# Column sums per tile inside the periods, and reordered top layers, in a recommendation tower on one core

## The chip, the cores and the metric

The kernel runs on one core of one Trainium2 chip. The metric is device time in microseconds, the median of several executions; one more execution is recorded by the hardware profiler. Engines: TensorE (PE; its weight loads are PEld), VectorE (DVE), ScalarE (ACT), GpSimd (POOL), SyncE (SP, which issues DMAs here).

## What is computed

1024 samples, 32 embedding tables of width 32, two layers of a compressed interaction network (CIN), then a three-layer perceptron, all in float32:

```python
e = stack([tbl_f[ids[:, f]] for f in range(32)], axis=1)         # 1024 x 32 x 32 (fields, d)
prev, outs = e, []
for W in (filter_0, filter_1):                                   # to 128 columns each
    z = einsum('bhd,bmd->bhmd', e, prev).reshape(b, h * m, d)
    prev = relu(einsum('bpd,pn->bnd', z, W[0]))
    outs.append(prev)
s = sum(concatenate(outs, axis=1), axis=-1)                      # 1024 x 256, summed over d
h = concatenate([s, dense_ctx], axis=1)                          # 1024 x 272
h = relu(h @ W_top1 + b_top1)                                    # 512
h = relu(h @ W_top2 + b_top2)                                    # 256
y = h @ W_top3                                                   # 1
```

The sums over d of layer 1 and of layer 2 are what the code calls z1 and z2, the "column sums" below.

## The kernel before, in words

The batch is cut into 8 tiles of 128 samples. One step handles one tile and one of the 32 values of d; four steps are a period (GROUPS = 64 periods, 8 per tile, numbered from 0).

Layer 2 of a step is 8 banks (slots) of 512 columns. TensorE fills each with three matmuls (`g_bank`, L735 to L737: high parts, and the two cross terms of high and low parts of float32 numbers). The banks rotate through a ring of six PSUM banks g_ps0 to g_ps5: a bank is filled again only when the engine that reads it has released it. `OWNER = "SVASVASV"` says who scales each slot by the embedding value: S slots go through ScalarE (`scale_out`, L429) to GpSimd (L330, L336), two steps ahead; V slots are scaled and added on DVE (`scale_and_add`, L559, four instructions); A slots are scaled in place by ScalarE (L438) and added by DVE (`add_scaled`, L567). Two more PSUM banks exist: c_ps, where layer 1 of the next period is made by chunks of matmuls (L713, L720), and xt_ps, for transposes.

Everything is written out in program order, one program per engine. `period(g)` runs over 32 slots (4 steps of 8), and tables place the other work at slots: `add_sum1` adds layer 1 of a period, after the ReLU, into sum1 of its tile; `join` folds the layer-2 results of the period before in three stages (L573, L577, L586) and adds them into sum2. These accumulators still have 512 columns, four partial sums for 128 columns. `sum_z1` and `sum_z2` (L596, L591) reduce the four.

Before the change those reductions are made only at the end, in the last period (period 63) for the first four tiles and some of layer 2, and after it for the rest. The top layers work on two halves of 512 samples. Each half needs z1 and z2 of four tiles; z2 has first to be transposed (`transpose_z2`, L744). Each input is split into a high part (`input_high`, ACT, L447) and a low part (`input_low`, DVE, L602). Layer one of a half is four output blocks o, each of seven matmuls (L799 for the dense features, then three for z1 and three for z2, L804 to L806). ScalarE makes h1 twice for each block (L510, L511), DVE the low part (L695). Layer two has two output blocks of 12 matmuls per half (L816 to L818), then ScalarE's h2 (L516), then the output rows (L824, L520). All four blocks of layer one, of both halves, use g_ps0 to g_ps3, and the first of them waits for every bank of layer 2:

```python
elif o == 0:
    pe.wait_ge(added, ALL_STEPS * ACC_OPS)
```

Of the kernel before, what the change touches and what calls it, by code (L numbers as in the profile page):

```python
# [7 lines left out]
ALU = mybir.AluOpType  # L8
# [66 lines left out]
Z2_SLOT, Z1_SLOT, Z2_T_SLOT = [3, 22], 6, 14  # L75
IN1_SLOT, IN2_SLOT = (10, 12), (18, 20)
# [18 lines left out]
def dlrm_tower(nc, ids, dense, tables, w_top1, b_top1, w_top2, b_top2, w_top3, w0_a, w0_b, w1,  # L95
               x_rows, out):
    ctx = ExitStack()
    with ctx:
# [6 lines left out]
        def sem(name):  # L105
# [10 lines left out]
        in_hi_a = sb("in_hi_a", [P, 2, HALF], F32R)  # L116
        in_lo_a = sb("in_lo_a", [P, 2, HALF], F32R)
# [11 lines left out]
        sum1 = sb("sum1", [P, TILES, COLS])  # L129
        sum2 = sb("sum2", [P, TILES, STEPS * N2])  # L130
# [17 lines left out]
        z1 = z[:, 1, 0:2, :].rearrange("p a n -> p (a n)")  # L148
        z2 = z[:, 1, 2:4, :].rearrange("p a (t n) -> p (a t) n", n=N2)
# [245 lines left out]
        def _(act):  # L395
# [45 lines left out]
            def input_high(a, layer):  # L441
                if layer == 0:
                    act.wait_ge(z1_ready, a + 1)
                else:
                    act.wait_ge(z2_t, a + 1)
                src = (z1[:, a * HALF:(a + 1) * HALF], xt_ps[:, :])[layer]
                act.activation(in_hi[a][:, layer, :], src, ACT.Copy).then_inc(in_hi_ready, 1)  # L447

            def period(g):
                last = g == GROUPS - 1  # L450
                for s in range(SLOTS):
# [10 lines left out]
                    if last and s == IN2_SLOT[0]:  # L462
                        input_high(0, 1)
                    if last and s == IN1_SLOT[0]:
                        input_high(0, 0)
# [38 lines left out]
            input_high(1, 0)  # L504
            for a in range(2):
                if a:
                    input_high(1, 1)
                for o in range(HID1 // P):
                    act.wait_ge(m1_done, a * (HID1 // P) + o + 1)
                    act.activation(h1[a][:, o, :], g_ps[o][:, :], ACT.Relu, bias=bt1[:, o:o + 1]).then_inc(h1_ready, 1)  # L510
                    act.activation(h1_hi[a][:, o, :], g_ps[o][:, :], ACT.Relu, bias=bt1[:, o:o + 1])\  # L511
                        .then_inc(h1_ready, 1)
            for a in range(2):
                for o in range(HID2 // P):
                    act.wait_ge(m2_done, a * (HID2 // P) + o + 1)
                    act.activation(h2[a][:, o, :], g_ps[HID1 // P + o][:, :], ACT.Relu, bias=bt2[:, o:o + 1])\  # L516
# [6 lines left out]
        def _(dve):  # L523
# [13 lines left out]
            def add_sum1(g):  # L537
                total = sum1[:, g // PER_TILE, :]
# [30 lines left out]
            def join(g, stage):  # L569
# [35 lines left out]
            def period(g):  # L605
                last = g == GROUPS - 1
                for s in range(SLOTS):
# [253 lines left out]
```

## Time and profile before

| | |
|---|---|
| median of 3 runs | 1781.24 us (1780.3 to 1783.62) |
| profiled execution | 1782.76 us, its span 1781.0 us |
| PE, DVE, ACT, POOL busy | 96%, 87%, 83%, 77% of the span |
| mean granted clock of TensorE | 0.993 of 2.4 GHz |
| last bank of layer 2 on TensorE | starts at 1737.30 us |
| first matmul of the top layers | starts at 1746.52 us |

All times within a trace are microseconds from the start of the span. The engines are all busy for most of the span, so the shares say little; what matters is who waits for whom in a stretch, and for how long. PE's busy time counts overlapping matmuls, so the distance from one start to the next is the better measure of its pace.

### The profile page before, as it was taken

The page shows a single profiled execution, that of the slowest core. Times are in us where ns is not written, and L with a number is a line of the kernel's source. Part 1 is how long each engine was busy: PE and PEld are TensorE (multiplying, and loading weights), DVE is VectorE, ACT ScalarE, POOL GpSimd, SP SyncE. Part 2 cuts the span into 40 slices and gives each one's busy share as a digit, 9 for nine tenths or more (in the row PEclk, how much of TensorE's full clock was granted, in tenths as well). Part 3 has the DMA queues.
Part 4 walks back from the last instruction along what each step waited for, and adds up shares of the span by engine and source line. Part 5 has one row for each costly group of instructions (what it writes and reads, how often), then busy time and mean ns, then how long its engine had stood idle before and what let it go on. Part 6 is the DMA issues. An engine that isn't in the chain of part 4 may idle for free.

```text
span 1781.0 us, 27137 instructions
## 1 busy us (share of the span) xinstructions
PE 1706.3 (96%) x6935; PEld 1294.4 (73%) x6935; DVE 1544.7 (87%) x4013; ACT 1482.6 (83%) x5364; POOL 1372.0 (77%) x1091
## 2 busy tenths in 40 slices
PE   0799999999999999999999999999999999999987
PEld 0577777777777777777777777777777777777765
DVE  2489898998999899899988989899998889989895
ACT  1588888888888888888888888888988888888873
POOL 7499967988688976999679986899769996666630
PEclk9999999999999999999999999999999999999988
DMA  4222221121122211222212211222122121111100
GB/s 101 76 71 62 65 73 62 60 76 64 60 68 70 64 64 72 65 63 70 69 61 66 76 63 60 69 76 62 61 72 67 58 72 67 57 65 72 38 1 1
DMA packets 78480, 113.18 MB, mean 64 GB/s; under 512 B 8802, under 2 KB 30626, under 8 KB 78323
## 3 DMA queue, kind: packets, MB, share of 16 engines
q1 hardware_dynamic: 70131, 107.23, 17.0%
q0 software_dynamic: 8192, 4.21, 2.4%
q8 instruction: 55, 0.90, 0.2%
q14 instruction: 102, 0.84, 0.1%
HBM read 103.16 MB, written 8.26 MB: 63 GB/s over the span
## 4 chain that ended last, share of the span: by engine, by line
PE 79%; DVE 7%; POOL 6%; issue 4%; ACT 4%; DMA 0%; DVEq 0%; POOLq 0%; ACTq 0%
PE g_ps L735 22%; PE g_ps L736 22%; PE g_ps L737 22%; PE c_ps L720 11%; DVE run L559 4%; POOL emb L322 3%; DVE run L567 2%; ACT scaled L429 2%; ACT g_ps L438 1%; POOL z L343 1%; POOL scaled L336 1%; POOL scaled L330 1%; PE c_ps L713 1%; POOL z_far L348 0%; PE xt_ps L705 0%
## 5 line engine op out<-in xcount | busy, mean ns | idle before, releaser
L735 PE MATMUL g_ps<-w_hi,p_hi 128*128 128x512 f32 x2048 | 913.8, 446 | 12.6 <-DVE run L559 5.0
L429 ACT ACTIVATE scaled<-g_ps,emb 128x128 f32<-128x128 f32 x3072 | 886.6, 416 | 46.6 <-PE g_ps L737 45.6
L737 PE MATMUL g_ps<-w_hi,p_lo 128*128 128x512 f32 x2048 | 804.1, 393 | 0.0
L736 PE MATMUL g_ps<-w_lo,p_hi 128*128 128x512 f32 x2048 | 803.6, 392 | 0.0
L438 ACT ACTIVATE g_ps<-g_ps,emb 128x128 f32<-128x128 f32 x2048 | 590.0, 385 | 168.8 <-PE g_ps L737 168.5
L559 DVE SCALAR_TENSOR_TENSOR run<-g_ps,emb,run 128x128 f32<-128x128 f32 x2048 | 575.9, 343 | 58.2 <-PE g_ps L737 20.7
L735 PEld LDWEIGHTS g_ps<-w_hi,p_hi 128*128 128x128 f32 x2048 | 385.9, 188 | 171.1 <-issue 59.5
L336 POOL TENSOR_TENSOR scaled<-scaled 128x512 f32<-128x512 f32 x256 | 345.0, 1348 | 190.9 <-ACT scaled L429 171.7
L736 PEld LDWEIGHTS g_ps<-w_lo,p_hi 128*128 128x128 f32 x2048 | 386.0, 188 | 130.8 <-issue 60.6
L567 DVE TENSOR_TENSOR run<-g_ps,run 128x512 f32<-128x512 f32 x512 | 352.2, 688 | 109.1 <-ACT g_ps L438 87.8
L737 PEld LDWEIGHTS g_ps<-w_hi,p_lo 128*128 128x128 f32 x2048 | 385.4, 188 | 84.3
L330 POOL TENSOR_TENSOR scaled<-scaled 128x512 f32<-128x512 f32 x256 | 337.3, 1317 | 91.5 <-ACT scaled L429 89.1
L343 POOL TENSOR_TENSOR z<-x_here,z 128x512 f32<-128x512 f32 x252 | 339.8, 1349 | 14.2 <-DMA z<-x_rows 12.4
L322 POOL DMA_INDIRECT emb<-tbl,ids_sb x256 | 276.0, 1078 | 61.2 <-issue 44.2
L559 DVE SCALAR_TENSOR_TENSOR run<-g_ps,emb,scaled 128x128 f32<-128x128 f32 x1024 | 285.5, 340 | 7.6 <-POOL scaled L336 5.7
L720 PE MATMUL c_ps<-z,w_sum 128*128 128x512 f32 x512 | 261.4, 592 | 3.5 <-POOL z L343 3.5
L720 PEld LDWEIGHTS c_ps<-z,w_sum 128*128 128x128 f32 x512 | 96.4, 189 | 25.1 <-issue 4.8
L573 DVE TENSOR_TENSOR run<-run 128x1024 f32<-128x1024 f32 x64 | 91.2, 1424 | 0.0
L348 POOL TENSOR_TENSOR z_far<-x_here,z_far 96x512 f32<-96x512 f32 x63 | 84.4, 1340 | 0.0
L577 DVE TENSOR_TENSOR run<-run 128x512 f32<-128x512 f32 x64 | 72.4, 1132 | 0.0
L528 DVE TENSOR_TENSOR z_far<-z_far 32x512 fp32r<-32x512 f32 x64 | 57.6, 900 | 2.0
L417 ACT ACTIVATE z_far<-z_far 96x512 fp32r<-96x512 f32 x64 | 42.3, 661 | 13.3 <-POOL z_far L348 9.4
(92 smaller groups left out, 435.6 us busy)
## 6 DMA issues: line engine op xcount, KB each, us to landing
z<-x_rows SPq DMA_DIRECT2D x252, 256.0 KB
x_here<-x_rows SPq DMA_DIRECT2D x63, 256.0 KB
z_far<-x_rows SPq DMA_DIRECT2D x63, 192.0 KB
x_rows<-xt SPq DMA_DIRECT2D x126, 64.0 KB
emb<-tbl,ids_sb POOLq DMA_INDIRECT x256
z<-W_top SPq DMA_DIRECT2D x2, 512.0 KB, 5.7
z<-w_a SPq DMA_DIRECT2D x1, 256.0 KB
z<-w_b SPq DMA_DIRECT2D x1, 192.0 KB
```

Source lines behind the costliest of these rows:

```text
L322: pool.indirect_dma_start(out=emb[:, tile % 2, field, :], out_offset=None, in_=tables[field], in_offset=bass.IndirectOffsetOnAxis(ap=ids_s ...
L330: pool.tensor_tensor(buf[:, 0:512], buf[:, 0:512], buf[:, 512:1024], ALU.add).then_inc(tree, 1)
L336: pool.tensor_tensor(buf[:, 0:512], buf[:, 0:512], buf[:, 1024:1536], ALU.add).then_inc(s_summed, 1)
L343: pool.tensor_tensor(chunk(par, k), x_here[:, par, :], chunk(par, k), ALU.mult).then_inc(z_ready, 1)
L429: last = act.activation(scaled[:, step % SCALED_BUFS, (at * HPB + j) * N2:(at * HPB + j + 1) * N2], ring(step, slot)[:, j * N2:(j + 1) * N ...
L438: last = act.activation(part, part, ACT.Copy, scale=scalar_of(step, slot, j))
L559: dve.scalar_tensor_tensor(out=to, in0=ring(step, slot)[:, j * N2:(j + 1) * N2], scalar=scalar_of(step, slot, j), in1=start, op0=ALU.mult, ...
L567: dve.tensor_tensor(to, ring(step, slot)[:, :], to, ALU.add).then_inc(added, 1)
L720: last = pe.matmul(c_ps[:, :], w0_sum[:, ORDER[k], :], chunk(g % 2, k), start=(k == 0), stop=(k == CHUNKS - 1))
L735: pe.matmul(to, hi, w_hi, start=True, stop=False)
L736: pe.matmul(to, hi, w_lo, start=False, stop=False)
L737: pe.matmul(to, lo, w_hi, start=False, stop=True).then_inc(ready, 1)
```

## The change

Five things are done together.

1. sum1 and sum2 hold two tiles instead of eight, and z1 and z2 get buffers of their own. Each tile is reduced by itself, inside the periods: z1 in the seventh period of its tile at slot 20, z2 in the second period of the next tile at slot 12. Only the last tile's z2 is left for the end.
2. The inputs of half 0 (transposes of z2, high and low parts) are made in period 61, and those of z1 of half 1 in period 63. Half 1 has in_hi and in_lo buffers of its own.
3. The first blocks of layer one are written to c_ps and xt_ps, which are idle by then, the others to ring banks in the order in which these come free; each waits for its own bank alone.
4. The order on TensorE is new: half 0's layer one, the z1 part of two blocks of half 1, the transposes of the last z2, the z1 part of the other two, layer two of half 0 with the z2 part of half 1 between its two blocks, then layer two of half 1 and the outputs.
5. h1 of the halves swap places, and DVE makes half 0's low parts before the z2 input of half 1.

The core of the diff:

```diff
-Z2_SLOT, Z1_SLOT, Z2_T_SLOT = [3, 22], 6, 14
-IN1_SLOT, IN2_SLOT = (10, 12), (18, 20)
+Z1_GROUP, Z1_SLOT = PER_TILE - 2, 20
+Z2_GROUP, Z2_SLOT = 1, 12
+IN_GROUP, IN_GROUP_B = GROUPS - 3, GROUPS - 1
+Z2_T_SLOT, IN_HI_SLOT, IN_LO_SLOT = 2, (4, 12), (11, 19)
...
+        left = [g_ps[(len(STREAM) + i) % RING] for i in range(RING)]
+        h1_ps = [[c_ps, xt_ps, left[0], left[1]], [left[2], left[3], xt_ps, left[0]]]
+        h2_ps = left[4:6]
+        z2_ps = [xt_ps, c_ps]
+        y_ps = [left[1], c_ps]
...
+            def sum_z2(tile):
+                dve.wait_ge(sum2_done, (tile + 1) * PER_TILE)
+                dve.tensor_reduce(z2[:, tile, :], sum2[:, tile % 2, :].rearrange("p (c n) -> p n c", n=N2),
+                                  AX.X, ALU.add).then_inc(z2_ready, 1)
...
+                    if g % PER_TILE == Z1_GROUP and s == Z1_SLOT:
+                        sum_z1(g // PER_TILE)
+                    if g >= PER_TILE and g % PER_TILE == Z2_GROUP and s == Z2_SLOT:
+                        sum_z2(g // PER_TILE - 1)
+                    for layer in range(2):
+                        if g == IN_GROUP and s == IN_LO_SLOT[layer]:
+                            input_low(0, layer)
+                    if g == IN_GROUP_B and s == IN_LO_SLOT[0]:
+                        input_low(1, 0)
...
-            sum_z1(TILES // 2, TILES).then_inc(z1_ready, 1)
             for stage in range(3):
                 join(GROUPS - 1, stage)
-            dve.wait_ge(sum2_done, GROUPS)
-            sum_z2(TILES - 1, TILES).then_inc(z2_ready, 1)
-            input_low(1, 0)
+            sum_z2(TILES - 1)
...
+            def multiply_inputs(a, o, layer):
+                to, w = h1_ps[a][o][:, :], slice(o * P, (o + 1) * P)
+                if layer == 0:
+                    pe.matmul(to, wd_3[0:3 * ROWS, w], dense_t3[0:3 * ROWS, a * HALF:(a + 1) * HALF],
+                              start=True, stop=False)
+                if o == 0:
+                    pe.wait_ge(in_lo_ready, order_in[a, layer])
...
+            def multiply_hidden(a, o):
+                if a:
+                    pe.wait_ge(h2_ready, o + 1)
+                else:
+                    pe.wait_ge(added, acc_done(*STREAM[-RING:][4 + o]))
...
+            for o in range(HID1 // P):
+                if o == 0:
+                    pe.wait_ge(sum1_done, GROUPS)
+                if o >= 2:
+                    pe.wait_ge(added, acc_done(*STREAM[-RING:][o - 2]))
+                for layer in range(2):
+                    multiply_inputs(0, o, layer)
+            for o in range(2):
+                pe.wait_ge(added, acc_done(*STREAM[-RING:][2 + o]))
+                multiply_inputs(1, o, 0)
+            transpose_z2(1)
+            for o in (2, 3):
+                pe.wait_ge(h1_ready, 2 * o)
+                multiply_inputs(1, o, 0)
+            multiply_hidden(0, 0)
+            for o in range(HID1 // P):
+                multiply_inputs(1, o, 1)
+            multiply_hidden(0, 1)
+            for o in range(HID2 // P):
+                multiply_hidden(1, o)
```

How this moves the instructions, in three places. A row names line, operation, what is written and read, and the shape; x4 stands for four alike. On DVE, the first part of the last period before (L559 is a V slot, L567 an A slot, L573 a join):

```order
L567 TENSOR_TENSOR run<-g_ps,run 128x512
L591 TENSOR_REDUCE z<-sum 128x512
L559 SCALAR_TENSOR_TENSOR run<-g_ps,emb,run 128x128 x4
L573 TENSOR_TENSOR run<-run 128x4x256
L567 TENSOR_TENSOR run<-g_ps,run 128x512
L596 TENSOR_REDUCE z<-sum 128x512
L559 SCALAR_TENSOR_TENSOR run<-g_ps,emb,run 128x128 x4
L559 SCALAR_TENSOR_TENSOR run<-g_ps,emb,scaled 128x128 x4
L567 TENSOR_TENSOR run<-g_ps,run 128x512
L602 TENSOR_TENSOR in_lo_a<-z,in_hi_a 128x512
L559 SCALAR_TENSOR_TENSOR run<-g_ps,emb,run 128x128 x4
```

The same stretch in the changed kernel (L567 is now a V slot, L575 an A slot, L581 a join, L611 `input_low`):

```order
L575 TENSOR_TENSOR run<-g_ps,run 128x512
L567 SCALAR_TENSOR_TENSOR run<-g_ps,emb,run 128x128 x4
L581 TENSOR_TENSOR run<-run 128x4x256
L575 TENSOR_TENSOR run<-g_ps,run 128x512
L567 SCALAR_TENSOR_TENSOR run<-g_ps,emb,run 128x128 x4
L567 SCALAR_TENSOR_TENSOR run<-g_ps,emb,scaled 128x128 x4
L575 TENSOR_TENSOR run<-g_ps,run 128x512
L611 TENSOR_TENSOR in_lo<-z,in_hi 128x512
L567 SCALAR_TENSOR_TENSOR run<-g_ps,emb,run 128x128 x4
```

Both reduces have left this stretch; one subtraction stays, for the other half. On DVE after the last slot, before:

```order
L559 SCALAR_TENSOR_TENSOR run<-g_ps,emb,run 128x128 x4
L596 TENSOR_REDUCE z<-sum 128x512
L573 TENSOR_TENSOR run<-run 128x4x256
L577 TENSOR_TENSOR run<-run 128x4x128
L586 SCALAR_TENSOR_TENSOR sum<-run,sum 128x512
L591 TENSOR_REDUCE z<-sum 128x128
L602 TENSOR_TENSOR p_lo<-z,p_hi 128x512
L695 TENSOR_TENSOR w_lo<-emb,w_hi 128x512 x4
L602 TENSOR_TENSOR p_lo<-xt_ps,p_hi 128x512
```

and in the changed kernel:

```order
L567 SCALAR_TENSOR_TENSOR run<-g_ps,emb,run 128x128 x4
L581 TENSOR_TENSOR run<-run 128x4x256
L585 TENSOR_TENSOR run<-run 128x4x128
L594 SCALAR_TENSOR_TENSOR sum<-run,sum 128x512
L600 TENSOR_REDUCE z<-sum 128x128
L697 TENSOR_TENSOR w_lo<-z,w_hi 128x512 x4
L611 TENSOR_TENSOR in_lo<-c_ps,in_hi 128x512
```

The joins now follow the last V slot directly. On TensorE, around the transposes of the last z2, before, with buffer numbers (L799 and L804 to L806 are layer one, L744 the transposes):

```order
L799 MATMUL g_ps3<-dense_t3,wd_3 128x512
L804 MATMUL g_ps3<-in_hi_a,wt1_hi 128x512
L805 MATMUL g_ps3<-in_lo_a,wt1_hi 128x512
L806 MATMUL g_ps3<-in_hi_a,wt1_lo 128x512
L804 MATMUL g_ps3<-in_hi_a,wt1_hi 128x512
L805 MATMUL g_ps3<-in_lo_a,wt1_hi 128x512
L806 MATMUL g_ps3<-in_hi_a,wt1_lo 128x512
L744 MATMUL xt_ps<-ident,z 128x128 x4
```

and in the changed kernel (L756 and L761 to L763 are layer one, L749 the transposes, L776 layer two):

```order
L756 MATMUL g_ps5<-dense_t3,wd_3 128x512
L761 MATMUL g_ps5<-in_hi_1,wt1_hi 128x512
L762 MATMUL g_ps5<-in_lo_1,wt1_hi 128x512
L763 MATMUL g_ps5<-in_hi_1,wt1_lo 128x512
L749 MATMUL c_ps<-ident,z2 128x128 x4
L756 MATMUL xt_ps<-dense_t3,wd_3 128x512
L761 MATMUL xt_ps<-in_hi_1,wt1_hi 128x512
L762 MATMUL xt_ps<-in_lo_1,wt1_hi 128x512
L763 MATMUL xt_ps<-in_hi_1,wt1_lo 128x512
```

Ahead of the transposes stand now 28 matmuls of half 0 and eight of half 1; behind them come eight more of half 1 and then layer two.

## Rows read from the trace of the kernel before

**Rows 1.** Waits of PE, whole span: us in total, times, longest
```profile
PE g_ps L799 <- DVE run L559: 8.3, 1, 8.3
PE g_ps L735 <- DVE run L559: 5.0, 3, 2.7
PE g_ps L735 <- DVE run L567: 3.9, 10, 0.9
```
**Rows 2.** Timeline of DVE, last period and after: start, duration, instruction, idle before
```profile
1714.37 3.78 DVE L591 TENSOR_REDUCE z<-sum 128x512 f32<-128x2048 f32 x1
...
1720.82 3.70 DVE L596 TENSOR_REDUCE z<-sum 128x512 f32<-128x2048 f32 x1
...
1727.30 0.82 DVE L602 TENSOR_TENSOR in_lo_a<-z,in_hi_a 128x512 fp32r<-128x512 f32 x1
...
1730.71 1.13 DVE L559 SCALAR_TENSOR_TENSOR run<-g_ps,emb,run 128x128 f32<-128x128 f32 x4 [0.76 <-PE g_ps L737]
...
1733.73 0.69 DVE L567 TENSOR_TENSOR run<-g_ps,run 128x512 f32<-128x512 f32 x1 [0.64 <-ACT g_ps L438]
1734.33 0.68 DVE L602 TENSOR_TENSOR in_lo_a<-xt_ps,in_hi_a 128x512 fp32r<-128x512 f32 x1
1734.93 1.11 DVE L559 SCALAR_TENSOR_TENSOR run<-g_ps,emb,run 128x128 f32<-128x128 f32 x4
...
1737.16 2.78 DVE L591 TENSOR_REDUCE z<-sum 128x384 f32<-128x1536 f32 x1
...
1745.34 1.13 DVE L559 SCALAR_TENSOR_TENSOR run<-g_ps,emb,run 128x128 f32<-128x128 f32 x4
...
1750.02 1.21 DVE L573 TENSOR_TENSOR run<-run 128x1024 f32<-128x1024 f32 x1
...
1752.71 1.08 DVE L591 TENSOR_REDUCE z<-sum 128x128 f32<-128x512 f32 x1
```
**Rows 3.** Timeline of PE, top layers
```profile
1746.52 0.79 PE L799 MATMUL g_ps<-dense_t,wd 96*128 96x512 f32 x1 [8.25 <-DVE run L559]
...
1755.61 0.60 PE L744 MATMUL xt_ps<-ident,z 128*128 128x128 f32 x4
1755.96 0.48 PE L799 MATMUL g_ps<-dense_t,wd 96*128 96x512 f32 x1
...
1764.10 0.39 PE L816 MATMUL g_ps<-w_hi,wt_hi 128*128 128x512 f32 x1
...
1774.75 0.39 PE L818 MATMUL g_ps<-w_hi,wt_lo 128*128 128x512 f32 x1
1775.07 1.88 PE L824 MATMUL c_ps<-z,wt 128*1 128x512 f32 x4
```
**Rows 4.** Stretch view: length, busy of PE, PEld, DVE, ACT, POOL, PEclk, DMA, GB/s
```profile
1746.50:1756.00 9.50, 9.48 (x33) 7.63 (x33) 9.40 (x9) 4.51 (x8) 0.00 (x0) 0.71 0.00 0
```
**Rows 5.** Timeline of DVE, period 62: an A slot, then a V slot
```profile
1702.78 0.69 DVE L567 TENSOR_TENSOR run<-g_ps,run 128x512 f32<-128x512 f32 x1
1703.58 1.12 DVE L559 SCALAR_TENSOR_TENSOR run<-g_ps,emb,run 128x128 f32<-128x128 f32 x4
```
**Rows 6.** Timeline of ACT, one pair of h1
```profile
1764.30 0.69 ACT L510 ACTIVATE z<-g_ps,bt 128x512 f32<-128x512 f32 x1 [0.35 <-PE g_ps L806]
1764.89 0.68 ACT L511 ACTIVATE w_hi<-g_ps,bt 128x512 fp32r<-128x512 f32 x1
```
**Rows 7.** Timelines of DVE and PE, period 17: slot 13 and its bank's next use
```profile
531.61 0.69 DVE L567 TENSOR_TENSOR run<-g_ps,run 128x512 f32<-128x512 f32 x1
...
533.14 0.39 PE L735 MATMUL g_ps<-w_hi,p_hi 128*128 128x512 f32 x1
```
**Rows 8.** Instructions of two tiles: count, duration ns min/median/max, first and last start
```profile
L577 DVE TENSOR_TENSOR run<-run x64: 678/1095/2397, 118.3 to 1751.3; 128x512 f32<-128x512 f32 x64
...
L543 DVE SCALAR_TENSOR_TENSOR sum<-c_ps,sum x56: 671/675/681, 87.1 to 1695.9; 128x512 f32<-128x512 f32 x56
```
**Rows 9.** Timeline of POOL, last period
```profile
1714.06 1.29 POOL L330 TENSOR_TENSOR scaled<-scaled 128x512 f32<-128x512 f32 x1 [2.08 <-ACT scaled L429]
```

More of the change, by code:

```diff
@@ L115, in dlrm_tower @@
         z_far_3 = sb("z_far_3", [P, COLS], F32R)
-        in_hi_a = sb("in_hi_a", [P, 2, HALF], F32R)
-        in_lo_a = sb("in_lo_a", [P, 2, HALF], F32R)
+        in_hi = [sb(f"in_hi_{a}", [P, 2, HALF], F32R) for a in range(2)]
+        in_lo = [sb(f"in_lo_{a}", [P, 2, HALF], F32R) for a in range(2)]
         w0_sb = z[:, 1, :, :].rearrange("p a (b n) -> p (a b) n", n=N1)\
@@ L128, in dlrm_tower @@
         run = sb("run", [P, 2, STEPS, HPB, N2])
-        sum1 = sb("sum1", [P, TILES, COLS])
-        sum2 = sb("sum2", [P, TILES, STEPS * N2])
+        sum1 = sb("sum1", [P, 2, COLS])
+        sum2 = sb("sum2", [P, 2, STEPS * N2])
+        z1 = sb("z1", [P, BATCH])
+        z2 = sb("z2", [P, TILES, N2])
         ident = sb("ident", [P, P])
@@ L442, in input_high @@
                 if layer == 0:
-                    act.wait_ge(z1_ready, a + 1)
+                    act.wait_ge(z1_ready, (a + 1) * (TILES // 2))
                 else:
                     act.wait_ge(z2_t, a + 1)
-                src = (z1[:, a * HALF:(a + 1) * HALF], xt_ps[:, :])[layer]
+                src = (z1[:, a * HALF:(a + 1) * HALF], z2_ps[a][:, :])[layer]
                 act.activation(in_hi[a][:, layer, :], src, ACT.Copy).then_inc(in_hi_ready, 1)
             def period(g):
-                last = g == GROUPS - 1
                 for s in range(SLOTS):
@@ L461, in period @@
                         scale_in_place(block, slot)
[L462 to L465, printed above, removed]
+                    for layer in range(2):
+                        if g == IN_GROUP and s == IN_HI_SLOT[layer]:
+                            input_high(0, layer)
+                    if g == IN_GROUP_B and s == IN_HI_SLOT[0]:
+                        input_high(1, 0)
                     if s == XE_SLOT and g >= 0 and g + 3 < GROUPS and (g + 3) % PER_TILE == 0:
@@ L537, in add_sum1 @@
             def add_sum1(g):
[L538 removed]
+                total = sum1[:, g // PER_TILE % 2, :]
                 if g % PER_TILE == 0:
@@ L787, in _ @@
                 period(g)
+            for o in range(HID1 // P):
+                if o == 0:
+                    pe.wait_ge(sum1_done, GROUPS)
+                if o >= 2:
+                    pe.wait_ge(added, acc_done(*STREAM[-RING:][o - 2]))
+                for layer in range(2):
+                    multiply_inputs(0, o, layer)
[3 more added lines that the diff above has]
+            transpose_z2(1)
@@ L821, in _ @@
-            for a in range(2):
+                    pe.wait_ge(in_lo_ready, order_in[1, 1])
+                else:
+                    pe.wait_ge(h1_ready, 2 * (HID1 // P))
                 for k in range(HID2 // P):
```

101 lines of the change are left out of this document (33 added, 68 removed).

## The prediction, made before the changed kernel had run

> **What bounds the kernel now.** I read the waits first. In the 64 periods TensorE is the bound: it waits on VectorE's consumption of a bank only in short pieces, 3.9 us in 10 waits (the L567 row) and 5.0 in 3 (the L559 row), against one wait of 8.3 us in front of L799, the first matmul of the top layers [rows 1]. So the end of the program is where a change can pay. There I read three timelines. VectorE (DVE) in the last period carries, between the bank work, a z2 reduce (3.78 us), a z1 reduce (3.70), two in_lo subtractions (0.82, 0.68) and another z2 reduce (2.78) [rows 2]. Its last bank ends at 1745.34 + 1.13 = 1746.47, and at 1746.52 TensorE starts the top layers, at the half clock for a good part: the granted clock is 0.71 over 1746.5 to 1756 [rows 3, 4]. From there it runs 28 + 28 layer-one matmuls, 48 layer-two matmuls and the output rows, which begin at 1775.07; the span ends 5.93 us after that [rows 3]. In the last period and after it, then, DVE is the bound up to the last bank, and TensorE after it.
>
> The sum is made against the profiled execution, 1782.76 us with a span of 1781.0. The median of the three runs, 1781.24, lies 1.52 below it; I take my difference off the median.
>
> **Part 1, the last period on DVE.** What an operation costs when it stands between an A bank's add and a V bank's first operation: the V starts 0.80 after the add when nothing is between (1702.78 to 1703.58 [rows 5]) and 1.20 after it with a 0.68 subtraction between (1733.73 to 1734.93 [rows 2]). So the net cost is the duration less 0.28, since the operation covers the hand-over. All five operations stand in such places. Taking them out saves 3.78 + 3.70 + 0.82 + 0.68 + 2.78 - 5 x 0.28 = 10.36. The two waits of DVE that remain in that period (0.76 for TensorE, 0.64 for ScalarE [rows 2]) come from TensorE having been stopped and slowed by the reduces before; I let both go: 1.40. Added: the subtraction for half 1, layer 1 (0.68 - 0.28 = 0.40), and in the period before the z1 reduce of tile 7, 1.08 - 0.28 = 0.80, the 1.08 being the duration of the one reduce of this size [rows 2]. DVE works there without idle time, so I count the whole 0.80; from 0 (a bank's worth of slack takes it) to 1.0. Last bank: 1746.47 - 10.36 - 1.40 + 0.40 + 0.80 = 1735.91.
>
> What is late next? TensorE may start the last bank once the sixth bank before it is read, and that is the A bank of slot 21, after which DVE still has about 7.4 us of bank work (V at 1.04 to 1.13, A at 0.6 to 0.7 and the hand-overs). So TensorE ends its banks near 1730, and DVE, not TensorE, sets the end of this stage.
>
> **Part 2, the start of the top layers.** Before, the first L799 waited for every bank to be added. Now output block 0 goes to c_ps and block 1 to xt_ps, both idle, and the blocks after them into ring banks that DVE reads at 1730 to 1733. TensorE has 28 matmuls of half 0 and 8 of half 1 (layer 1 and dense part of two blocks) that need no z2 of tile 7. At 0.2267 us each (48 matmuls from 1764.10 to 1774.75 + 0.23 [rows 3]) that is 8.2 us, 1730 to 1738.2, beside DVE's last banks. It costs nothing on the path; if that cover were gone it would be all 8.2.
>
> **Part 3, from the last bank to the output.** On DVE the joins and the last z2 reduce take 3.77 us (1750.02 to 1752.71 + 1.08 [rows 2]) but follow the last bank at once, where before a 3.7 us z1 reduce stood between. So z2 is complete at 1735.91 + 0.1 + 3.77 = 1739.8. Then TensorE: four transposes, 0.35 (1755.61 to 1755.96 [rows 3]); the 8 matmuls of blocks 2 and 3 of half 1; 12 of layer two, block 0: 20 x 0.2267 = 4.53. That is 1739.9 + 0.35 + 4.53 = 1744.8. Then four groups of three finish half 1. Its block 0 is done 0.68 + 0.16 later (a matmul takes 0.39, of which 0.23 is its slot [rows 3]), at 1745.6, and ScalarE begins the pairs of h1: one pair each 1.17 us (0.59 from the first to the second start, then 0.58 [rows 6]), four pairs to 1750.3. The first h2 stands behind them in ScalarE's queue (0.7), and TensorE's layer two of half 1 waits for it, because it writes the same bank: to 1751.1. TensorE by itself would be there at 1744.8 + 24 x 0.2267 = 1750.2, so this new wait costs 0.9; I bound it by 0 and 1.5. The last 24 matmuls take 5.44, and the output rows start at 1756.5 in place of 1775.07: 18.5 us earlier. What follows them is as before.
>
> **Part 4, the periods.** Seven z1 and seven z2 reduces of 1.08 us come into periods that TensorE bounds, each 0.80 net on DVE. Does DVE have that much slack? At slot 13, behind the z2 reduce, in the worst of the seven periods that get one, DVE ended an A bank at 531.61 + 0.69 = 532.30, and TensorE reused that bank at 533.14: 0.84 of slack [rows 7]. 0.80 just fits. At the other end stands GpSimd: a DVE operation with both inputs in SBUF (the join L577) takes 0.68 alone, 1.10 at its median and 2.40 at most, while one with an input in PSUM (L543) never leaves 0.671 to 0.681 in 56 [rows 8]. A reduce reads one SBUF operand. The 3.78 one ran from 1714.37 with GpSimd's add at 1714.06 to 1715.34 beside it [rows 9], and the 3.70 one had no neighbour: 0.08 between them. So I cost the 14 at nothing, plus 0.2 for chance stalls, bounded by 0 and 14 x 0.80 = 11.2.
>
> The Trainium skill, VectorE: DVE Perf Modes, Rules for kernel authors, warns of a tensor_reduce on the hot path, which runs at 1x only; by the 0.96 GHz of its Specifications 512 elements would be 0.53 us, an estimate, and the 14 would hide with room to spare. The row has 1.08, twice that, and the row decides.
>
> Two subtractions for half 0 move to period 61 (0.68 each on DVE, 0.40 net, and two copies on ScalarE). Between them and the last period DVE and ScalarE have waits on TensorE that take such delays up: 0. The first of them has both inputs in SBUF, and the row of before at 1727.30 shows 0.82 for it against 0.68 [rows 2], so 0 to 1.
>
> The Trainium skill, SBUF — State Buffer, section "SBUF: two separate sides", speaks against that one: a DVE operation with two SBUF inputs and a GpSimd operation that reads SBUF shut each other out for a whole instruction. The L577 rows agree for joins, and by the rule the sum would be up to 1 us worse.
>
> The first four transposes of z2 move to period 61 too, where TensorE is the bound: +0.35. The own buffers and the halved sum1 and sum2 (two tiles) move no instruction; a tile is reduced eight periods before its buffer comes round again.
>
> **Sum.** -18.5 + 0.35 + 0.2 = -18.0 (rounded): span 1763.0, profiled execution 1764.8, median 1781.24 - 18.0 = 1763.2 us.
>
> **Rivals.**
> *The clock falls in the tail.* TensorE has nothing for about 1.6 us before the transposes and is paced by DVE for the 13 us before. Against: that is far less than the 8.3 us gap of before. For: before, 0.71 over 9.5 us means 5.5 us at 1.2 GHz, of which half was lost. One such stretch again costs 2.75: 1766.0.
> *The reduces reach TensorE.* If the slack of 0.84 is already used in most of the 14 periods, each costs a good part of its 0.80; half of 11.2 gives 1768.8, all of it 1774.4. For it: the joins that L577 shows at 2.40 stand in some of the same periods. Against: in most of the trace the waits on DVE are short.
> *The early half isn't early.* If TensorE ends its banks with DVE rather than 5 us ahead (ScalarE's queue holding up the last A banks, say), the 36 matmuls are only partly covered: up to 8.2 - 3.9 (the joins and the reduce still cover them) = 4.3: 1767.5.
> *Slower than before.* The 14 reduces are shut out by GpSimd as the worst join is: 1.08 + (2.40 - 0.68) = 2.80 each, 2.52 net, with no slack left: 14 x 2.52 = 35 us, which makes 1798. It decides from 18 / 14 = 1.3 us of stall per reduce. The 3.78 row speaks against it.
>
> **Chances.** Forecast 0.70, clock 0.12, reduces 0.09, early half 0.06, slower 0.03. The forecast's own range is 1761 (no wait for h2, the z1 of tile 7 free) to 1766; with the rivals that lie beside it, and the half case of the reduces, 1760 to 1770 leaves out under 2 in 10. Faster by over 0.2% (3.6 us, about what a measurement here tells from no change) has 0.95, within it 0.02, slower 0.03.
>
> **What would show it.** After: the last bank's V on DVE ends 10 to 11 us earlier and no reduce above 1.1 us is left; c_ps takes L756 before DVE's last bank; no wait of TensorE over 2 us between the last bank and the output; the wait before layer two of half 1 is 0.5 to 1.5 and is released by ScalarE; TensorE's waits on DVE in the periods stay under 6 us in all. Wrong would be: reduces of over 1.5 us in the periods, TensorE waits on DVE of over 10 us there, or a granted clock under 0.9 after the last bank.

## The result, and the profile after

The changed kernel takes 1773.11 us (median of 5 runs, 1771.22 to 1774.06) against 1782.08 for the kernel before (5 runs, 1780.3 to 1785.99): a ratio of 0.9946, 95% interval [0.9935, 0.9957]. It is 9.0 us faster where 18.0 were forecast, and the time lies outside the range of 1760 to 1770. The profiled execution took 1772.17 us with a span of 1770.4, where 1763.0 was forecast for the span. So 7.4 us are to be found. The end of the program is read first, since the forecast saw nearly all of the gain there.

VectorE (DVE) at the end, timeline of the changed kernel (start, duration, instruction); it answers to [rows 2]. L567 is a V slot, L581 the first join, L600 the sum for z2, L611 an in_lo subtraction:

```profile
1728.49 1.15 DVE L611 TENSOR_TENSOR in_lo<-z,in_hi 128x512 fp32r<-128x512 f32 x1
...
1742.55 1.13 DVE L567 SCALAR_TENSOR_TENSOR run<-g_ps,emb,run 128x128 f32<-128x128 f32 x4
1743.71 1.23 DVE L581 TENSOR_TENSOR run<-run 128x1024 f32<-128x1024 f32 x1
...
1746.42 1.02 DVE L600 TENSOR_REDUCE z<-sum 128x128 f32<-128x512 f32 x1
```

TensorE (PE), timeline of the same stretch, with idle time and its releaser in brackets; it answers to [rows 3]. L737 begins a bank, L756 an output block of layer one, L749 transposes z2, L776 is layer two, L850 the output rows:

```profile
1737.01 0.50 PE L737 MATMUL g_ps<-w_hi,p_hi 128*128 128x512 f32 x1 [0.23 <-DVE run L575]
1737.81 0.39 PE L756 MATMUL c_ps<-dense_t,wd 96*128 96x512 f32 x1
...
1747.50 0.66 PE L749 MATMUL c_ps<-ident,z 128*128 128x128 f32 x4 [1.17 <-DVE z L600]
...
1758.82 0.50 PE L776 MATMUL g_ps<-w_hi,wt_hi 128*128 128x512 f32 x1 [0.64 <-ACT z L524]
...
1764.49 1.88 PE L850 MATMUL g_ps<-z,wt 128*1 128x512 f32 x4
```

The last stretch of the changed kernel (its length, busy time of PE, PEld, DVE, ACT, POOL, PEclk, DMA, GB/s), beside [rows 4]:

```profile
1740.00:1771.00 31.00, 26.27 (x108) 18.41 (x106) 12.87 (x24) 13.72 (x23) 0.00 (x0) 0.99 0.00 1
```

The top layers begin at 1737.81, 5.9 us before DVE's last bank ends at 1742.55 + 1.13 = 1743.68. The wait of 8.25 us is gone, the granted clock is 0.99 over the tail where it was 0.71 over 9.5 us, z2 is complete 3.76 after the last bank (3.77 forecast), and the new wait before half 1's layer two is 0.64, released by ScalarE (0.9 forecast). From DVE's last bank to the output rows it is 1764.49 - 1743.68 = 20.8 us, forecast 20.6, before 28.6. The tail is right. But DVE's last bank ends only 2.8 us earlier than before, forecast 10.6.

Waits of TensorE in the changed kernel (us in total, times, longest), beside [rows 1]; L575 is the add of an A slot, the old L567:

```profile
PE g_ps L737 <- DVE run L575: 8.4, 19, 1.2
...
PE g_ps L737 <- DVE run L567: 0.6, 2, 0.3
```

The wait on A slots went from 3.9 in 10 to 8.4 in 19. The reduces themselves are not at fault, as the groups of DVE show (count, busy us, mean ns, idle before): they take what the forecast took, 1.07. L591, the first sum2 of a tile, is in the same view at 1016 ns, where L583 of before had 663.

```profile
L605 DVE TENSOR_REDUCE z<-sum 128x128 f32<-128x512 f32 x8 | 8.5, 1067 | 0.0
L600 DVE TENSOR_REDUCE z<-sum 128x128 f32<-128x512 f32 x8 | 8.5, 1063 | 0.0
L591 DVE TENSOR_SCALAR sum<-run 128x512 f32<-128x512 f32 x8 | 8.1, 1016 | 0.0
```

To see where the time goes I took, from TensorE's timelines, the start of the seventh bank of each period in both kernels. By period 61 the changed kernel is 5.78 us late. Three of the seven periods with the z2 reduce of the tile before (25, 33 and 41) are each followed by a loss (the other four are taken up at the end of the experiments): 1.65, 1.36 and 1.38 from the one seventh bank to the next, net 1.74, 1.42 and 1.44 with the two periods behind. Periods 61 and 62 add 0.53 and 1.73. Here is the first of the losses, in the timeline of all engines (L585 is the second join, L536 z_far's low part, L330 GpSimd's gather, L338 its first add, L351 a product):

```profile
738.78 1.07 DVE L600 TENSOR_REDUCE z<-sum 128x128 f32<-128x512 f32 x1
...
745.52 0.99 POOL L330 DMA_INDIRECT emb<-tbl,ids_sb  x1
745.88 0.68 DVE L585 TENSOR_TENSOR run<-run 128x512 f32<-128x512 f32 x1
...
750.46 1.30 POOL L351 TENSOR_TENSOR z<-x_here,z 128x512 f32<-128x512 f32 x1
750.87 1.44 DVE L536 TENSOR_TENSOR z_far<-z_far 32x512 fp32r<-32x512 f32 x1
...
753.19 1.31 POOL L338 TENSOR_TENSOR scaled<-scaled 128x512 f32<-128x512 f32 x1
753.38 1.41 DVE L591 TENSOR_SCALAR sum<-run 128x512 f32<-128x512 f32 x1
...
758.87 0.95 POOL L330 DMA_INDIRECT emb<-tbl,ids_sb  x1 [0.30 <-issue]
759.60 2.62 DVE L581 TENSOR_TENSOR run<-run 128x1024 f32<-128x1024 f32 x1
759.84 1.29 POOL L338 TENSOR_TENSOR scaled<-scaled 128x512 f32<-128x512 f32 x1
...
762.88 0.50 PE L737 MATMUL g_ps<-w_hi,p_hi 128*128 128x512 f32 x1 [0.83 <-DVE run L575]
```

The same place in the kernel before (L577 second join, L322 gather, L343 product, L528 z_far's low part, L583 first sum2):

```profile
744.25 0.68 DVE L577 TENSOR_TENSOR run<-run 128x512 f32<-128x512 f32 x1
744.29 1.50 POOL L322 DMA_INDIRECT emb<-tbl,ids_sb  x1
...
749.62 0.72 DVE L528 TENSOR_TENSOR z_far<-z_far 32x512 fp32r<-32x512 f32 x1
749.75 1.74 POOL L343 TENSOR_TENSOR z<-x_here,z 128x512 f32<-128x512 f32 x1
...
751.41 0.42 DVE L583 TENSOR_SCALAR sum<-run 128x512 f32<-128x512 f32 x1
```

Before, the join came 0.04 ahead of the gather, the gather took 1.50 instead of 0.99, and from there GpSimd came second each time: DVE kept its 0.68, 0.72 and 0.42, and GpSimd's product took 1.74. In the changed kernel the reduce puts the join 0.36 behind the gather. GpSimd is then 0.5 us further on, its product starts 0.41 ahead of z_far's low part, and DVE's two next operations come second: 1.44 and 1.41. The first join of the next period is held too, 2.62 where the same join took 1.22 in the kernel before (757.50). The order of recorded starts does not explain this one: it began 0.24 ahead of the add, which kept its 1.29, and inside a gather that the add followed directly. TensorE, which has no wait on DVE in the 5 us after any of the seven z2 reduces, waits 0.83 a period later.

### The profile page after: what moved, and what is told of

Its sections match the earlier page's. It is cut to its first block, busy times and chain, and to the rows that moved or that the text cites. A ratio compares the mean times of both kernels' runs of the same rounds, so it can differ in the third digit from the quotient of the medians.

```text
span 1770.4 us, 27152 instructions
## 1 busy us (share of the span) xinstructions
PE 1703.8 (96%) x6935; PEld 1286.5 (73%) x6935; DVE 1547.5 (87%) x4024; ACT 1481.2 (84%) x5364; POOL 1365.0 (77%) x1091
## 4 chain that ended last, share of the span: by engine, by line
PE 72%; DVE 11%; ACT 6%; issue 6%; POOL 5%; DMA 0%; DVEq 0%; POOLq 0%; ACTq 0%
PE g_ps L737 20%; PE g_ps L738 20%; PE g_ps L739 20%; PE c_ps L722 10%; DVE run L567 7%; DVE run L575 4%; ACT scaled L437 3%; ACT g_ps L446 2%; POOL emb L330 2%; POOL z L351 1%; POOL scaled L344 1%; PE c_ps L715 1%; POOL z_far L356 0%; ACT xe L408 0%; POOL scaled L338 0%
## 5 line engine op out<-in xcount | busy, mean ns | idle before, releaser
L737 PE MATMUL g_ps<-w_hi,p_hi 128*128 128x512 f32 x2048 | 915.3, 447 | 12.9 <-DVE run L575 8.4
L567 DVE SCALAR_TENSOR_TENSOR run<-g_ps,emb,run 128x128 f32<-128x128 f32 x2048 | 575.9, 343 | 56.0 <-PE g_ps L739 19.3
L737 PEld LDWEIGHTS g_ps<-w_hi,p_hi 128*128 128x128 f32 x2048 | 385.0, 188 | 179.4 <-issue 57.5
L575 DVE TENSOR_TENSOR run<-g_ps,run 128x512 f32<-128x512 f32 x512 | 352.4, 688 | 102.5 <-ACT g_ps L446 80.5
L338 POOL TENSOR_TENSOR scaled<-scaled 128x512 f32<-128x512 f32 x256 | 340.7, 1331 | 87.1 <-ACT scaled L437 84.6
L351 POOL TENSOR_TENSOR z<-x_here,z 128x512 f32<-128x512 f32 x252 | 342.1, 1358 | 12.5 <-DMA z<-x_rows 11.5
L330 POOL DMA_INDIRECT emb<-tbl,ids_sb x256 | 269.4, 1052 | 61.3 <-issue 44.5
L567 DVE SCALAR_TENSOR_TENSOR run<-g_ps,emb,scaled 128x128 f32<-128x128 f32 x1024 | 285.6, 340 | 7.4 <-POOL scaled L344 5.7
L581 DVE TENSOR_TENSOR run<-run 128x1024 f32<-128x1024 f32 x64 | 92.1, 1439 | 0.0
L585 DVE TENSOR_TENSOR run<-run 128x512 f32<-128x512 f32 x64 | 71.3, 1113 | 0.0
L536 DVE TENSOR_TENSOR z_far<-z_far 32x512 fp32r<-32x512 f32 x64 | 55.6, 868 | 2.0
```

Source lines behind the costliest of these rows:

```text
L330: pool.indirect_dma_start(out=emb[:, tile % 2, field, :], out_offset=None, in_=tables[field], in_offset=bass.IndirectOffsetOnAxis(ap=ids_s ...
L338: pool.tensor_tensor(buf[:, 0:512], buf[:, 0:512], buf[:, 512:1024], ALU.add).then_inc(tree, 1)
L351: pool.tensor_tensor(chunk(par, k), x_here[:, par, :], chunk(par, k), ALU.mult).then_inc(z_ready, 1)
L567: dve.scalar_tensor_tensor(out=to, in0=ring(step, slot)[:, j * N2:(j + 1) * N2], scalar=scalar_of(step, slot, j), in1=start, op0=ALU.mult, ...
L575: dve.tensor_tensor(to, ring(step, slot)[:, :], to, ALU.add).then_inc(added, 1)
L737: pe.matmul(to, hi, w_hi, start=True, stop=False)
```

## The experiments

The theory (A in the expectations): a reduce costs nothing by itself, but shifts VectorE by less than a microsecond, and this decides whether DVE's operations that read and write SBUF alone stand in front of GpSimd's instructions or behind them. Its rivals (B and the others there): the reduces cost by their own length, or the slow periods are chance and have nothing to do with them.

The table has, for each kernel, the median, the ratio to the kernel before on the same chip with its interval, and how late the seventh bank of three periods and the last bank of all start against the first trace of before.

| kernel | median us | ratio | period 26 | 61 | 63 | last bank |
|---|---|---|---|---|---|---|
| changed | 1773.11 | 0.9946 [0.9935, 0.9957] | 1.25 | 5.78 | 8.04 | -0.29 |
| again | 1772.90 | 0.9956 [0.9940, 0.9973] | 0.44 | 4.64 | 6.88 | -1.43 |
| z1_small | 1772.89 | 0.9953 [0.9936, 0.9970] | 1.84 | 6.93 | 9.16 | 0.85 |
| z2_small | 1766.30 | 0.9917 [0.9900, 0.9933] | -0.54 | -0.34 | 1.91 | -6.41 |
| z2_gt5 | 1769.21 | 0.9935 [0.9918, 0.9951] | 0.24 | 0.40 | 3.63 | -4.69 |
| before_again | 1784.09 | 0.9998 [0.9983, 1.0014] | 1.76 | 5.83 | 5.87 | 4.46 |
| sums_only | 1780.55 | 0.9988 [0.9976, 1.0000] | 2.69 | 6.86 | 9.09 | 0.80 |
| small_products | 1765.29 | 0.9897 [0.9872, 0.9921] | -0.83 | -1.55 | 0.69 | -7.66 |
| moved2 | 1773.34 | 0.9945 [0.9926, 0.9964] | 3.12 | 8.62 | 9.62 | 0.57 |
| best | 1765.04 | 0.9906 [0.9891, 0.9922] | -1.81 | -0.11 | 0.94 | -8.15 |
| small_adds | 1768.25 | 0.9928 [0.9915, 0.9941] | -0.29 | 1.72 | 3.95 | -4.34 |

**again** is the changed kernel unaltered.

> The changed kernel once more, unaltered. Theory A (the z2 reduces in the second period of a tile, where GpSimd makes the gathers, push VectorE's two-SBUF-operand joins into GpSimd's work, and TensorE waits): the steps by which each period's bank starts fall behind those of the kernel before come back at the same places, about 1.0 to 1.7 us each behind periods 17, 26, 34 and 42 and 1.7 in period 62, and the time is 1771 to 1774. Rival B (chance phase between GpSimd and VectorE, no matter what was moved): the steps stand at other periods, with another sum by period 61 than the 5.8 us of the first trace.

The losses behind periods 26, 34 and 42 came back at 1.37 each. That behind period 17 did not: against the first trace of before, 0.98 was lost in the first trace of the change and 1.60 won in this one. Three of the losses came back with the kernel; the first 20 periods differ from run to run.

**z1_small and z2_small** take one kind of reduce away: of tiles 0 to 6 only 8 of the 128 columns are summed.

```diff
-                dve.tensor_reduce(z2[:, tile, :], sum2[:, tile % 2, :].rearrange("p (c n) -> p n c", n=N2),
+                cols = slice(0, N2 if tile == TILES - 1 else 8)
+                dve.tensor_reduce(z2[:, tile, cols], sum2[:, tile % 2, :].rearrange("p (c n) -> p n c", n=N2)[:, cols, :],
```

> The z1 reduce of tiles 0 to 6 makes only 8 of 128 columns (left out: the other 120 sums of those tiles; the buffers are zeroed at the start). Theory A: these seven, in periods without gathers, cost nothing, and the time stays at 1771.5 to 1774. Rival C (every reduce costs, because VectorE has no 0.8 us to spare): about 2.5 us faster, 1769 to 1771.

> The z2 reduce of tiles 0 to 6 makes only 8 of 128 columns (left out: the other 120 sums of those tiles; the buffers are zeroed at the start). Theory A: the seven reduces cause the 5 us lost in periods 8 to 61, so the last V slot on VectorE ends near 1738.5 instead of 1743.7 and the time is about 1768. Rival B: the loss stays, 1771 to 1774.

Beside again on the same chip (1772.90), the seven z1 reduces are free at their place (1772.89) and the seven z2 reduces cost 6.6 us, somewhat more than the 5 us expected. In z2_small the order of before is back at that place: the join at 743.71 takes 0.68, the gather at 743.74 takes 1.51, z_far's low part 0.72.

**z2_gt5** leaves all the work in and moves the z2 reduce four periods on.

```diff
-Z2_GROUP, Z2_SLOT = 1, 12
+Z2_GROUP, Z2_SLOT = 5, 12
```

> The z2 reduce goes from the second period of the next tile to the sixth, where GpSimd gathers no more. All work is done. Theory A: the 5 us in periods 8 to 61 go, time about 1768 to 1769. Rival C (the 0.8 us of VectorE is too much in any period): no gain, 1772 to 1774, with the steps now in the sixth periods. Rival B: no gain, steps at other places.

The three losses go, with the same instructions: it is the place that costs, not the reduce. Period 61, which here gets the last of these reduces, costs 1.51 in place of 0.53, and period 62 still 1.72.

**before_again** asks what of this is chance.

> The kernel before once more, for a second trace. All five traces with the change lose 2.1 to 2.4 us against the first trace of before between periods 1 and 7, though no reduce stands before period 6. If the first trace of before was a lucky phase, this one loses it too (period 7 begins about 2 us later against period 1 than in the first trace); if the changed buffers cause it, it doesn't.

Between periods 1 and 7 it lost 3.5 us against the first trace, so that loss is not the changed buffers'. The kernel before was 5.83 late itself at period 61, without one reduce in its periods up to there, and two of its losses stand at places of the changed kernel: 1.52 in period 26 and 0.89 in period 34. Its largest loss, 1.75 behind period 20, begins with 0.06 us. First the trace of before, then this one (second join, gather, z_far's low part, product):

```profile
589.32 0.68 DVE L577 TENSOR_TENSOR run<-run 128x512 f32<-128x512 f32 x1
589.37 1.50 POOL L322 DMA_INDIRECT emb<-tbl,ids_sb  x1
...
594.54 0.87 DVE L528 TENSOR_TENSOR z_far<-z_far 32x512 fp32r<-32x512 f32 x1
594.82 1.75 POOL L343 TENSOR_TENSOR z<-x_here,z 128x512 f32<-128x512 f32 x1
```

```profile
589.02 0.99 POOL L322 DMA_INDIRECT emb<-tbl,ids_sb  x1
589.08 0.68 DVE L577 TENSOR_TENSOR run<-run 128x512 f32<-128x512 f32 x1
...
593.97 1.30 POOL L343 TENSOR_TENSOR z<-x_here,z 128x512 f32<-128x512 f32 x1
594.25 1.56 DVE L528 TENSOR_TENSOR z_far<-z_far 32x512 fp32r<-32x512 f32 x1
```

So the rival of chance is half right: the mechanism is there without the change, and what the change did was to set it off in the same places each time. It may also be why runs of the kernel before spread so far (1777.86 to 1788.37 in 23 runs on one chip); two traces do not show that.

**sums_only** has the new sums, but the old order, banks and wait of the top layers.

```diff
-        h1_ps = [[c_ps, xt_ps, left[0], left[1]], [left[2], left[3], xt_ps, left[0]]]
-        h2_ps = left[4:6]
+        h1_ps = [g_ps[0:4], g_ps[0:4]]
+        h2_ps = g_ps[4:6]
...
+                    elif o == 0:
+                        pe.wait_ge(added, ALL_STEPS * ACC_OPS)
```

> The changed sums, without the new order of the top layers: layer one in g_ps0 to g_ps3 behind the last bank, the transposes between the halves, then layer two. Theory A: the periods lose the same, the last V slot on VectorE ends as in the changed kernel, but the top layers begin only there and at the half clock; 28 matmuls then stand on the path that the new order hides; time 1777 to 1779, so the order is worth about 5 us and the sums with the loss in the periods about 4. Rival: the order is worth nothing because VectorE's last z2 reduce decides, 1773.

It was slower than the 1777 to 1779 expected. The sums alone are worth 1.3 us by the medians, where about 4 were expected and where the interval reaches 1.0000, so that even a gain is not sure; the new order is worth 7 to 8 more, where about 5 were expected. From DVE's last bank to the end of the span it is 34.2 us here and 26.7 in the changed kernel. TensorE waits 5.8 us before the top layers, and then the granted clock is 0.50, the 1.2 GHz level, for 3.2 us and 0.74 for the next 3.0 (stretches, columns as above). The new order saves the wait and the slow start in one.

```profile
1744.80:1748.00 3.20, 3.18 (x8) 2.50 (x9) 3.10 (x4) 0.00 (x0) 0.00 (x0) 0.50 0.00 0
1748.00:1751.00 3.00, 3.00 (x11) 2.43 (x10) 1.25 (x2) 1.74 (x3) 0.00 (x0) 0.74 0.00 0
```

**small_products** cuts GpSimd's products of two periods of each tile to 8 columns.

```diff
+                cols = slice(0, 8 if (g - 2) % PER_TILE in (1, 2) else COLS)
+                pool.tensor_tensor(chunk(par, k)[:, cols], x_here[:, par, cols], chunk(par, k)[:, cols], ALU.mult)\
```

> The changed kernel, with GpSimd's products of the second and third period of each tile cut to 8 of 512 columns (left out: the other columns of those products of layer 1); the z2 reduce stays in the second period, at full size. Theory A (VectorE's joins run into GpSimd's work): GpSimd has 4 x 1.2 us less to do in each of these periods, the steps behind periods 26, 34 and 42 go or shrink to under 0.3, the time is about 1768.5. Rival C (the reduce's 0.8 us on VectorE is what TensorE waits for): they stay, 1771 to 1774.

A miss in its reason: the median is 7.8 under the changed kernel's, but the losses behind periods 26, 34 and 42 stayed (1.14, 1.11, 1.44). There DVE meets GpSimd's adds: in period 25 the second join takes 1.95, with an add recorded 0.08 behind its start. What went lies elsewhere, 3.4 us of it between periods 50 and 54, and the kernel before loses these 3.4 us too.

**moved2** was to be the best version: z2_gt5 with the z2 reduce of tile 6 in period 57, half 0's z1 inputs in period 59, in_lo(1, 0) at slot 27, and every z1 reduce at slot 23.

```diff
-Z1_GROUP, Z1_SLOT = PER_TILE - 2, 20
+Z1_GROUP, Z1_SLOT = PER_TILE - 2, 23
```

> All work done; five places moved: z2 reduces in the sixth period of the next tile (that of tile 6 in period 57, where no gathers run), z1 reduces at slot 23, behind the second join, in place of slot 20 ahead of it, the z1 inputs of half 0 in period 59, and half 1's z1 subtraction at slot 27 of the last period, where GpSimd has finished. Theory A: against the kernel with only the z2 reduces moved (1769.2) period 61 loses 0.5 in place of 1.5, period 62 about 0.8 in place of 1.7, and the subtraction 0.7 in place of 1.15: 1766.5 to 1767. Rival: VectorE is late by the same sum wherever these stand, 1769.

It missed by over 6 us. Periods 61 and 62 fell to 0.40 and 0.60, and in_lo to 0.68, as expected; but the z1 reduce at slot 23 cost 1.35 to 1.42 in each of the other seven tiles, 9.8 in all. The reduce of period 22 puts z_far's low part of the next period 0.06 behind GpSimd's add (L340):

```profile
670.47 1.10 DVE L607 TENSOR_REDUCE z<-sum 128x128 f32<-128x512 f32 x1
...
674.40 1.29 POOL L340 TENSOR_TENSOR scaled<-scaled 128x512 f32<-128x512 f32 x1 [1.01 <-ACT scaled L439]
674.46 1.78 DVE L538 TENSOR_TENSOR z_far<-z_far 32x512 fp32r<-32x512 f32 x1
...
679.72 0.51 PE L739 MATMUL g_ps<-w_hi,p_hi 128*128 128x512 f32 x1 [1.12 <-DVE run L577]
```

**best** keeps slot 23 for tile 7 alone and puts the other seven back to slot 20.

```diff
+Z1_AT = {(PER_TILE * tile + PER_TILE - 2) * SLOTS + (23 if tile == TILES - 1 else 20): tile for tile in range(TILES)}
```

> All work done: the sum for layer 2 of tiles 0 to 5 in the sixth period of the next tile, that of tile 6 in period 57, z1 of tiles 0 to 6 at slot 20 as in the changed kernel, z1 of tile 7 alone at slot 23 of period 62, half 0's layer-one inputs in period 59, in_lo(1, 0) at slot 27 of the last period. Theory A (a reduce costs by where it shifts VectorE's SBUF-only joins against GpSimd's adds): the 1.40 us that z1 at slot 23 cost in each of seven periods goes, the 0.40 and 0.60 us of periods 61 and 62 stay: 1769.2 - 1.1 - 1.1 - 0.5 = 1766.5 us, 1765 to 1768. Rival B (each reduce costs by its own length, or the slower periods are chance): no better than with the later z2 alone, 1769 to 1773 us.

1765.04 us, with all the work done, is 8.1 us under the changed kernel's median; by the ratios, 0.9906 against 0.9946, it is 7.1 us. It is the fastest kernel here that leaves nothing out. Against the kernel before on its chip (1781.84) that is 16.8 us; 18.0 were forecast for the change. Its trace still loses 1.36 in period 34, though no reduce stands between periods 31 and 36. The place shown for moved2 in its trace has DVE first, and it is the add that grows, from 1.29 to 1.46:

```profile
670.52 0.68 DVE L538 TENSOR_TENSOR z_far<-z_far 32x512 fp32r<-32x512 f32 x1
670.89 1.46 POOL L340 TENSOR_TENSOR scaled<-scaled 128x512 f32<-128x512 f32 x1 [1.01 <-ACT scaled L439]
```

**small_adds** takes away what DVE is said to meet: in the third and fourth period of each tile GpSimd's two adds have 8 columns.

```diff
+                n = 8 if step // STEPS % PER_TILE in (2, 3) else 512
+                pool.tensor_tensor(buf[:, 0:n], buf[:, 0:n], buf[:, 512:512 + n], ALU.add).then_inc(tree, 1)
```

> The changed kernel with GpSimd's two adds per step cut to 8 of 512 columns in the third and fourth period of each tile (that part of the sums is left out), where the later periods lost about 1.4 us each. Theory A (VectorE's joins are shut out by those adds): the losses between periods 26 and 27, 34 and 35, 42 and 43 go, and perhaps two chance ones, so about 5 us: 1768 us, 1766 to 1769.5. Rival B (the adds have no part in it; the reduce or the products hold VectorE up): the losses stay, 1771 to 1774 us.

The three losses went to 0.01 and below. New ones of 0.99 to 1.44 came two periods on, in seven tiles, where the adds have their full length again and meet DVE in just that way; one is in the first tile, ahead of which no z2 reduce stands, so cutting the adds turned orders of its own (period 28; L339 is the first add, L538 z_far's low part):

```profile
801.39 1.30 POOL L339 TENSOR_TENSOR scaled<-scaled 128x512 f32<-128x512 f32 x1
801.53 1.71 DVE L538 TENSOR_TENSOR z_far<-z_far 32x512 fp32r<-32x512 f32 x1
...
806.56 0.49 PE L739 MATMUL g_ps<-w_hi,p_hi 128*128 128x512 f32 x1 [1.13 <-DVE run L577]
```

**All traces side by side** show why the reduce turned the order so reliably, and where the other z2 reduces are. The length of a period, seventh bank to seventh bank, is set against the shortest that this period took in any trace.

- Periods 9, 25, 33 and 41 without a full z2 reduce (before, before_again, z2_small, z2_gt5, moved2, best: 24 cases). In 22 the second join and the gather start within 0.04 us of one another. In 19 of these the join is first, and nothing is lost behind. In three they start within 0.01 us, the gather keeps its 0.98 to 0.99, and 1.36 to 1.77 us are lost in the period behind: period 10 of the first trace of before, 26 of before_again (lines below), 34 of best. In the other two cases the join is 0.4 us ahead, and behind one of them 0.89 is lost.
- The same periods with the reduce (changed, again, z1_small, sums_only: 16 cases). In 15 the join is 0.33 to 0.48 us behind the gather, and behind all 16 periods 1.35 to 1.99 us are lost. (In small_products and small_adds GpSimd's own work is cut, so they are in neither list.)
- So there are four places, not three. The changed kernel loses 1.57 in period 10 too; the first trace of before happened to lose 1.77 there, so the difference did not show it. Net of the two periods behind, again loses 6.2 us more than z2_small at the four places, near the 6.6 of the medians.
- Behind period 17 all traces but those of moved2 and small_adds lose 0.8 us or more in period 18, with the reduce or without; behind 49, all but those of small_products and small_adds lose about 0.8 in period 50; behind 57 none loses.

The tie in before_again, on the timeline of all engines:

```profile
746.01 0.98 POOL L322 DMA_INDIRECT emb<-tbl,ids_sb  x1 [0.15 <-issue]
746.01 0.72 DVE L577 TENSOR_TENSOR run<-run 128x512 f32<-128x512 f32 x1
```

## Why the prediction was wrong

**Where the 7.4 us are.** The span was forecast at 1763.0 and is 1770.4. Periods 0 to 60: 5.78 in place of 0.2, 5.58 more. Period 61: 0.53 in place of 0.35, 0.18 more. Period 62: 1.73 in place of 0.80, 0.93 more. From the seventh bank of period 63 to DVE's last bank 10.83 were saved in place of 11.36, 0.53 more. The tail: 20.8 in place of 20.6, 0.2 more. Together 7.4. The medians add what is chance: the profile of before lay 0.68 above the median of its five runs (1.52 above that of the three that the forecast knew) and that of after 0.94 below its own, so the profiles differ by 10.6 where the medians differ by 9.0.

**The step that failed** is in part 4: "So I cost the 14 at nothing, plus 0.2 for chance stalls". Its first half holds. The 16 reduces take 1.02 to 1.08, the z1 ones at slot 20 are free, and no bank waits for the z2 ones directly; the slack of 0.84 [rows 7] was enough, with 0.08 left at the same place. What I did not ask is what stands next in DVE's queue and where it lands against GpSimd. I had the row for it: the second join took 0.68 at least, 1.10 at the median and 2.40 at most [rows 8]. I read that spread as a possible price of a reduce, and found that a reduce does not pay it. But the joins do, and a reduce moves them. About 4.6 of the 5.58 us are the three places that z2_gt5 empties by moving the reduce and small_adds by shortening GpSimd's adds; the remaining 1.0 lies in periods 0 to 20 and changes from run to run (again: 0.48 late at period 20, best: 1.85 early). By the medians of again and z2_small the term put at 0.2 is 6.6 us. Against the first trace of before it looks smaller, since that trace had by chance lost 1.77 at a fourth place already.

The Trainium skill has the rule: SBUF — State Buffer, section "Who interferes with whom", says that a tensor_reduce never contends with GpSimd, that a DVE instruction with two SBUF inputs does, and that "Issue order, not op shape, decides who blocks." The traces agree: 1.07 for the reduce beside any neighbour, and 0.06 us of order between 0.68 and 1.78 for z_far's low part. One row does not fit the last point, if the recorded starts are the order of issue: the join at 759.60 that began ahead of the add and waited for it. The page also has descriptor generation untouched by a tensor_tensor, as an inference; here the gather, which reads its ids from SBUF, took 1.50 for 0.99 behind a join, and the measurement decides. The prediction drew on that page for one subtraction alone, and used who is held, not who starts first.

**Part 1** was right in what it removes. Two of its prices were too low by the same cause. The z1 reduce of tile 7 was 0.80, "from 0 to 1.0"; period 62 lost 1.73, since the reduce pushed the second join into an add. GpSimd makes no products in this stretch (in before's trace neither), so its adds stand elsewhere, and the slot that is free in the other tiles is not. TensorE waited 1.22 in one piece (DVE, GpSimd and TensorE of the changed kernel):

```profile
1709.71 1.08 DVE L605 TENSOR_REDUCE z<-sum 128x128 f32<-128x512 f32 x1
...
1711.55 1.30 POOL L344 TENSOR_TENSOR scaled<-scaled 128x512 f32<-128x512 f32 x1 [0.77 <-ACT scaled L437]
1711.73 1.67 DVE L585 TENSOR_TENSOR run<-run 128x512 f32<-128x512 f32 x1
...
1714.05 0.50 PE L737 MATMUL g_ps<-w_hi,p_hi 128*128 128x512 f32 x1 [1.22 <-DVE run L575]
```

In best the reduce stands behind that join, and the period loses 0.64. The in_lo subtraction at 1728.49 took 1.15 and not 0.68, so 0.87 net and not 0.40: the bound of 0 to 1, which I gave for the one in period 61 alone, belonged to both.

**Parts 2 and 3** were right, in mechanism and in size: the covered start, the 3.77, the wait for h2, the h1 chain, and no loss of clock. The rival of the clock did not come; sums_only shows what it costs where the wait stays.

**The rivals.** Nearest was "the reduces reach TensorE", 1768.8 to 1774.4 at a chance of 0.09: the time is in it, but its mechanism (slack of 0.84 used up, each reduce paying part of its 0.80) is not what happened, since z1's seven cost nothing and moving z2's seven returns 3.7 (again to z2_gt5, one chip). "Slower than before" had the right culprit, GpSimd, and held the wrong instruction to be its victim. In the signs that the prediction listed, "TensorE's waits on DVE in the periods stay under 6 us in all" failed: 9.0, between that and the 10 from which I called the forecast wrong. The sign told little, since the kernel before had 8.9 by the same two rows [rows 1].

## What to carry to other kernels

An instruction that fits into an engine's slack is not free if the engine's next instructions and those of another engine hold each other up: ask which of the two will then start first, period by period, before costing it at nothing, and look for places where the two start almost together. A wide spread of one operation's duration in the trace (0.68 to 2.40 here) is the sign of it. A single join paid up to 1.78 us (2.46 for 0.68 in the changed kernel), more than a whole add of 1.3. The place can then be chosen: the same 14 reduces cost about 6 us at one set of slots and nothing that shows at another.

## What the runs showed of the hardware

- An exclusion between VectorE and GpSimd's adds and products works both ways, mostly by whichever starts first. GpSimd's product behind z_far's low part takes 1.74 for 1.30; behind an add by 0.06, z_far's low part takes 1.78 for 0.68.
- With the gather it was seen one way. A join 0.04 us ahead keeps its 0.68 and the gather behind it takes 1.50 for 0.99; a join 0.36 behind it leaves both at 0.68 and 0.99.
- A join recorded inside a gather that an add follows directly is held by that add, even where it began first: in the changed kernel's trace eight joins, 0.10 to 0.59 us ahead of the add, took 2.14 to 2.62 (0.68 or 1.22 alone), and one 0.75 ahead was not held. Why is open.
- It holds for an operation with one SBUF input too: the tensor_scalar of the first sum2 takes 0.42 alone and 1.41 behind an add. A tensor_reduce of one SBUF input is never lengthened: the full ones of one tile take 1.02 to 1.12 in all traces. Operations with an input in PSUM keep their duration, as in [rows 8].
- One such order, once turned, costs for two periods: in the changed kernel 1.65 us in period 26 and 0.41 in period 27, and 0.32 comes back in period 28. Two traces of the kernel before, 0.3 us apart there, part by 1.75 us over an order that 0.1 us decides.
- A tensor_reduce of 512 elements for each partition took 1.07 us, those of 2048 elements 3.70 and 3.78.
